# A two-layer gated attention kernel: an earlier identity load, a new order around the first chunk, and paced unused matmuls

**Profiler page.** The page is one execution under the profiler, slowest core; times in us unless marked ns, Lnnn a source line. Parts: engine busy times, 40 slices in busy tenths (PEclk is TensorE's granted clock), DMA queues, the critical chain, the costliest instruction groups (busy, mean ns, idle before and its releaser), DMA issues. The chain is left out here.

```text
span 226.4 us, 4502 instructions; the slowest of 8 cores (222.8 to 226.4 us)
## 1 busy us (share of the span) xinstructions
PE 180.7 (80%) x1622; PEld 123.5 (55%) x1622; DVE 162.1 (72%) x369; ACT 102.6 (45%) x215; POOL 108.4 (48%) x169
## 2 busy tenths in 40 slices
PE   0035198889989788585899798978899999999995
PEld 0011044345354223453676487857778788888884
DVE  6869649986883997998879868676938843446461
ACT  5213136885734879550137496424351532343200
POOL 8686088999532340044213556828821015656300
PEclk9999999998879999769799999999999999999999
DMA  3889986889876002100000000000000010000001
GB/s 96 235 198 228 255 203 158 214 210 262 268 201 39 3 0 56 51 0 0 3 1 1 3 0 0 3 0 0 6 0 0 3 46 3 0 0 4 0 4 46
DMA packets 15653, 15.85 MB, mean 70 GB/s; under 512 B 2365, under 2 KB 12158, under 8 KB 15630
## 3 DMA queue, kind: packets, MB, share of 16 engines
q1 hardware_dynamic: 12910, 14.37, 25.4%
q10 hardware_dynamic: 2720, 1.18, 2.1%
HBM read 11.74 MB, written 0.59 MB: 54 GB/s over the span
## 5 line engine op out<-in xcount | busy, mean ns | idle before, releaser
L556 DVE TENSOR_REDUCE neg_max<-bank 128x4 f32<-128x1024 f32 x32 | 37.6, 1221 | 10.7 <-PE bank L581 10.6
L581 PE MATMUL bank<-pack 64*128 64x256 bf16 x256 | 25.4, 308 | 21.9 <-DMA pack<-early 14.0
L484 ACT ACTIVATE probs<-bank 128x512 f32<-128x512 f32 x64 | 35.0, 598 | 16.6 <-PE bank L581 15.6
L1668 PE MATMUL bank<-probs,halves 128*128 128x256 bf16 x336 | 39.8, 273 | 0.3 <-DVE probs L1260 0.3
L1668 PEld LDWEIGHTS bank<-probs,halves 128*128 128x128 bf16 x336 | 32.4, 98 | 4.8 <-DVE probs L1260 0.6
L581 PEld LDWEIGHTS bank<-pack 64*128 64x128 bf16 x256 | 10.3, 99 | 40.6 <-DMA pack<-early 14.5
L1668 PE MATMUL bank<-early,halves 128*128 128x256 bf16 x216 | 27.3, 273 | 2.7 <-DVE probs L1260 2.6
L1260 DVE TENSOR_TENSOR probs<-probs,bank 128x256 f32<-128x256 f32 x28 | 11.7, 419 | 21.3 <-ACT probs L1047 10.4
L1668 PEld LDWEIGHTS bank<-early,halves 128*128 128x128 bf16 x216 | 19.5, 98 | 8.2 <-DVE probs L1260 4.3
L943 POOL TENSOR_TENSOR first<-probs,early 128x256 f32<-128x256 f32 x14 | 12.3, 883 | 23.6 <-DVE probs L1260 12.6
L1047 ACT ACTIVATE probs<-bank 128x256 f32<-128x256 f32 x28 | 10.7, 384 | 27.3 <-PE bank L1668 26.0
(11 more groups left out here) (225 smaller groups left out, 320.1 us busy)
## 6 DMA issues: line engine op xcount, KB each, us to landing
first<-in_L_ffn_w_dram SPq DMA_DIRECT2D x8, 256.0 KB, 6.9
pack<-early SPq DMA_DIRECT2D x31, 64.0 KB, 3.3
first<-in_L_ffn_W_dram SPq DMA_DIRECT2D x8, 224.0 KB, 5.0
spare<-in_L_ffn_B_dram SPq DMA_DIRECT2D x8, 224.0 KB, 3.9
first<-in_L_ffn_A_dram SPq DMA_DIRECT2D x5, 256.0 KB, 3.9
pack<-early ACTq DMA_DIRECT2D x17, 64.0 KB, 5.4
rows<-in_rows_dram SPq DMA_DIRECT2D x4, 256.0 KB, 5.2
first<-in_L_ffn_W_dram SPq DMA_DIRECT2D x3, 256.0 KB, 4.3
```

Source lines behind the costliest of these rows:

```text
L484: nc.scalar.activation(probs[:, i % PROBS, :, :].rearrange("p a q -> p (a q)"), s2[:, place_of_head[i] % 3, :], ACT.Exp, scale=SCALE).then ...
L556: nc.vector.tensor_reduce(neg_max[:, T % 2, :, h, :, 0], s1[:, 2 * (n % 2):2 * (n % 2) + 2, :].rearrange("p b (m l) -> p b m l", m=2), AX. ...
L581: return nc.tensor.matmul(out, pack[rows, T, side, h, k * P:(k + 1) * P], pack[rows, T, 1 - side, h, :], start=True, stop=True)
L1668: last = mm(out, lhs[a], rhs[b], start=start and i == k == 0, stop=stop and 3 * i + k == n - 1, skip_group_check=True)
```

**Starting point.**

- time, median of 3 runs: 227.86 us (227.84 to 228.66)
- the profiled execution's own time: 228.11 us
- its span, slowest core: 226.4 us
- PE busy (matmul): 180.7 us, 80%
- DVE busy: 162.1 us, 72%
- ACT busy: 102.6 us, 45%
- POOL busy: 108.4 us, 48%
- DVE row maxima (L556), 32 of 1221 ns: 37.6 us busy, 10.7 us idle before them
- ACT exponentials (L484), 64 of 598 ns: 35.0 us busy, 16.6 us idle before them
- PE matmuls of halves and `early` (L1668), 216 of 273 ns: 2.7 us idle before them, 2.6 of it released by DVE L1260

**Task.**

```python
# x, ctx: (64, 64, 256); per core 8 rows of the batch
x = x + tanh(g_xattn[0]) * cross_attention(layernorm(x), ctx, ctx, gamma)   # 8 heads over channels, softmax
x = x + tanh(g_ffn[0]) * bitlinear_ffn(layernorm(x), w1, w2)                # int8 rows, ternary weights, exact gelu
x = x + tanh(g_xattn[1]) * decayed_summary(layernorm(x), ctx, W_in, b_in, W_out, b_out, gamma, beta)
x = x + tanh(g_ffn[1]) * top2_lora_experts(layernorm(x), Wg, W1, W2, W3, A1, B1, A2, B2, A3, B3)

def cross_attention(q, k, v, gamma):     # (B, 64, 256) split into heads along the 64
    sm = softmax(einsum("bhdq,bhdl->bhql", qh, kh) / sqrt(8))
    return gamma * einsum("bhql,bhdl->bhdq", sm, vh)

def bitlinear_ffn(x, w1, w2):
    h = gelu(bitlinear(x, w1))           # bitlinear: rms norm, row scale 127/absmax, round; weight round(w/mean|w|) in -1..1
    return bitlinear(h, w2)

def decayed_summary(Z, kv, ...):         # scan of kv @ W_in.T + b_in with decay sigmoid(d), @ W_out.T + b_out, mean over time
    return layernorm(Z + summary) * gamma + beta

def top2_lora_experts(x, ...):           # for each of the two best experts e of a token
    x1 = x @ W1.T + (x @ A1[e].T) @ B1[e].T
    x3 = x @ W3.T + (x @ A3[e].T) @ B3[e].T
    x2 = silu(x1) * x3
    out += (x2 @ W2.T + (x2 @ A2[e].T) @ B2[e].T) * rw[e]
```

**Change tried.** Loading and attention: the identity is loaded right behind the input rows instead of behind w2; the copy of the first maxima stands ahead of the absolute sum of w2, and the matmul of the two sums behind the first pairs; the unused matmuls ahead of the first pair are 2, 2, 2, 2, 4, 4 in place of 6, 6, 6; the position sums come in two halves, at the turns of the second and third maxima; the products for the first half's denominators, numerators and factors stand between more pairs.

Middle: the turn of the rounded rows and the up products move ahead by a pair; the last three exponentials follow the first chunk's two Gelus; the low halves of W2 and B2 move into chunk 0's experts, that of B3 behind the scaling of the hidden rows; the second half's numerator copy and factor scaling go from VectorE to ScalarE, and its inversion to a later place; unused matmuls stand in smaller groups, behind waits of their own.

```diff
@@ sync @@
             for T in range(2, TILES):
                 load_rows(T)
+            sp.dma_start(ident[:, :], t["ident_dram"]).then_inc(sem("ident_in"), 16)
             load_part(sp, 0, 1, "hi")
...
             load("w2")
-            sp.dma_start(ident[:, :], t["ident_dram"]).then_inc(sem("ident_in"), 16)
@@ scalar @@
             normalize(3)
+            copy_maxima(0)
             absolute_sum(1)
-            copy_maxima(0)
-            totals_turned()
...
+                    if i == 1:
+                        totals_turned()
...
-            exponentials(0, HEADS_ALL)
+            exponentials(0, HEADS_ALL - 3)
             load_table(ACT.Gelu)
             act.wait_ge(att("v_copied"), TILES)
             gelu(0, 0)
+            gelu(0, 1)
+            load_table(ACT.Exp)
+            exponentials(HEADS_ALL - 3, HEADS_ALL)
+            square(0, 0)
             copy_pv(2 * TILES - 1)
-            gelu(0, 1)
-            square(0, 0)
             square(0, 1)
             hidden_turned(0, 0)
+            nums_read(1)
             scale_gains()
-            load_table(ACT.Exp)
+            factors_scaled(1)
@@ vector @@
                 low_half("W1")
+                x_turned(0)
                 low_half("W3")
-                x_turned(0)
-                for n in ("B1", "B3", "W2", "B2"):
-                    low_half(n)
+                low_half("B1")
                 hidden_scaled(0, 0)
                 hidden_scaled(0, 1)
-                invert(1)
+                low_half("B3")
                 first_factors(0)
...
                 block_scaled(0)
-                nums_read(1)
+                invert(1)
                 block_added(0)
@@ second_chunk_between @@
+                    if s == 5:
                         first_factors(1)
-                        for j in range(CT):
-                            add_first(1, j)
+                        add_first(1, 0)
+                elif at == 1:
+                    if s == 4:
+                        low_half("W2")
+                    if s == 5:
+                        add_first(1, 1)
                         stats(lambda j: xrow(1, j), 1, 2)
                     if s == 6:
                         plus_summary(1)
+                elif at == 2:
+                    if s == 3:
+                        low_half("B2")
+                    if s == 6:
                         stats(lambda j: d4s[1][:, j, :], 1, 3)
@@ pairs @@
-                    if n == -2:
+                    if n == 1:
                         totals()
-                    if -4 < n < 0:
-                        t["busy"](s2[:, 2, 0:D], 6, pack[:, 0, 1, 0, 0:P], pack[:, 0, 1, 0, :])
+                    if -6 <= n < 0:
+                        t["busy"](s2[:, 2, 0:D], 2 if n < -2 else 4, pack[:, 0, 1, 0, 0:P], pack[:, 0, 1, 0, :])
@@ tensor @@
             pairs(-LEAD, 19)
-            turn_dens(0)
+            turn_dens(0, (0, 1))
             pairs(19, 20)
+            turn_dens(0, (2, 3))
+            pairs(20, 21)
             turn_nums(0, 0)
-            pairs(20, 21)
+            pairs(21, 22)
             turn_nums(0, 1)
-            pairs(21, 22)
+            pairs(22, 23)
             turn_factors(0)
+            pairs(23, 24)
             sums_in(t["bank"][:, 6, 0:2 * NB])
-            pairs(22, 27)
+            pairs(24, 28)
             sums_out(t["bank"][0:NB, 6, D:2 * D])
-            pairs(27, 31)
+            pairs(28, 30)
             turn_xq(0)
-            pairs(31, 32)
+            pairs(30, 31)
...
             up(0, 0)
             up(0, 1)
-            pairs(32, 34)
-            turn_dens(1)
-            busy(6)
+            pairs(31, 34)
+            pe.wait_ge(att("exp_done"), HEADS_ALL)
+            busy(5, 1)
+            turn_dens(1, (0, 1))
+            busy(3)
+            turn_dens(1, (2, 3))
+            turn_nums(1, 0)
             turn_hidden(0, 0)
-            turn_nums(1, 0)
-            turn_hidden(0, 1)
+            turn_nums(1, 1)
             pe.wait_ge(prep("ternary"), 2)
             second_product(0, 0)
+            turn_hidden(0, 1)
+            busy(6)
             second_product(0, 1)
-            turn_nums(1, 1)
+            busy(13)
+            need(pe, "ys", 0, 1)
+            busy(8)
+            need(pe, "mv", 0, 3)
+            busy(18)
             turn_factors(1)
-            need(pe, "mv", 0, 3)
-            busy(24)
+            need(pe, "mv", 0, 4)
+            busy(12)
             turn_z(0)
```

More of the change, by code:

```diff
@@ L69 @@
 HIGH_POOL = ("A1", "A3", "W1", "W3", "B1", "B3", "B2", "W2", "A2")
-LOW_DVE = ("A1", "A3", "W1", "W3", "B1", "B3", "W2", "B2", "A2")
+LOW_DVE = ("A1", "A3", "W1", "W3", "B1", "B3", "A2", "B2", "W2")
 BF16_ONES = struct.unpack("<f", struct.pack("<I", 0x3F803F80))[0]
@@ L163, in wait_for_place @@
                     pe.wait_ge(sem("neg_rows"), k + 1)
-                    if k == 2:
-                        pe.wait_ge(prep("sums_sb"), 1)
+                    if k in (1, 2):
+                        pe.wait_ge(prep("kvsT"), k)
         def split(eng, ops, T, k, src, rest, name):
@@ L302, in sync @@
             sp.dma_start(t["WgT"][:, :, :], t["Wg_dram"]).then_inc(prep("in_last_layer"), 16)
-            sp.wait_ge(prep("sums_sb"), 3)
+            sp.wait_ge(prep("sums_sb"), 2)
             sp.dma_start(t["summ_dram"], t["summ"][0:NB, :].unsqueeze(1).to_broadcast([NB, HEADS, D])
@@ L408, in copy_maxima @@
                 nc.scalar.copy(neg_rows[:, T % 2, :], s2[0:64, place, 0:64].bitcast(BF16)).then_inc(sem("neg_rows"), 1)
+                if T in (1, 2):
+                    nc.scalar.copy(t["kvsT"][:, T - 1, :], s2[:, place, 64:64 + NB]).then_inc(prep("kvsT"), 1)
                 load_maxima(T)
@@ L419, in states_out @@
                 act.wait_ge(prep("bcol_s"), 1)
-                act.wait_ge(prep("sums_ps"), 2)
+                act.wait_ge(prep("sums_ps"), 1)
                 for m in range(2):
@@ L429, in totals_turned, with nums_read, factors_scaled @@
                 nc.scalar.copy(t["total"][:, :], t["bank"][:, 3, 480:482]).then_inc(prep("total"), 1)
+            def nums_read(j):
+                act.wait_ge(sem("turned"), 2 * j + 1)
+                act.wait_ge(sem("x_done"), j)
+                nc.scalar.copy(ratio, nums[j]).then_inc(sem("ratio"), 1)
+            def factors_scaled(j):
+                act.wait_ge(sem("inverse"), 2 * j + 1)
+                src = inverse[:, :].rearrange("p (c h) -> p c h", h=HEADS).unsqueeze(2).to_broadcast([P, 8, DH, HEADS])
+                nc.scalar.activation(recip.rearrange("p (c d h) -> p c d h", d=DH, h=HEADS), src, ACT.Identity,
+                                     scale=t["gain0"][:, :]).then_inc(sem("inverse"), 1)
             def summary_out():
-                act.wait_ge(prep("sums_ps"), 3)
+                act.wait_ge(prep("sums_ps"), 2)
                 nc.scalar.copy(t["summ"][0:NB, :], t["bank"][0:NB, 6, D:2 * D]).then_inc(prep("sums_sb"), 1)
-            def kvs_turned():
-                act.wait_ge(prep("sums_ps"), 1)
-                nc.scalar.copy(t["kvsT"][:, :, :].rearrange("p m b -> p (m b)"), s2[:, place_of_maxima[2] % 3, 64:64 + 2 * NB]).then_inc(prep("sums_sb"), 1)
             def absolute_sum(j):
@@ L485, in exponentials @@
                                          s2[:, place_of_head[i] % 3, :], ACT.Exp, scale=SCALE).then_inc(sem("exp_done"), 1)
-                    if i == 26:
-                        kvs_turned()
-                    if i == 42:
+                    if i == 1:
+                        totals_turned()
+                    if i == 46:
                         scaled_bias()
-                    if i == 45:
+                    if i == 49:
                         states_out()
-                    if i == 56:
+                    if i == 58:
                         summary_out()
@@ L497, in exponentials @@
                         copy_pv((i - 11) // 8)
-            return exponentials, copy_pv
+            return exponentials, copy_pv, nums_read, factors_scaled
         def vector(dve):
@@ L512, in invert @@
             def invert(j):
-                dve.wait_ge(sem("dens"), j + 1)
+                dve.wait_ge(sem("dens"), 2 * j + 2)
                 nc.vector.reciprocal(inverse[:, :], dens[j]).then_inc(sem("inverse"), 1)
-                dve.wait_ge(sem("inverse"), 2 * j + 1)
+                if j:
+                    return
+                dve.wait_ge(sem("inverse"), 1)
                 src = inverse[:, :].rearrange("p (c h) -> p c h", h=HEADS).unsqueeze(2).to_broadcast([P, 8, DH, HEADS])
@@ L616, in turn_maxima @@
                 place = place_of_maxima[T] % 3
-                if T == 2:
-                    t["position_sums"](s2[:, place, 64:64 + 2 * NB])
+                if T in (1, 2):
+                    t["position_sums"](s2[:, place, 64:64 + NB], T - 1)
                 pe.wait_ge(sem("neg_parts"), 4 * T + 4)
@@ L666, in pairs, with turn_dens @@
                         turn_maxima(T)
-            def turn_dens(j):
```

(65 more changed lines are left out.)

**Predicted.** Two waits at the start and one order of work in the middle decide, the end being a matmul chain that shifts along; -4.4 - 0.5 + 0.5 - 0.3 + 0.3 = -4.4 gives 223.5 us, range 221.0 to 226.6.

**After the run.** The edit cost 0.67% of the run time.

| | before | changed |
|---|---|---|
| median of 20 runs each | 228.75 us | 230.54 us |
| ratio changed to before, 95% interval | | 1.0067 (1.0036 to 1.0099) |
| profiled execution: span of the slowest core | 226.4 us | 227.8 us |
| profiled execution: spans of all cores | 222.8 to 226.4 us | 220.9 to 227.8 us |

The change makes the kernel about 1.5 us slower (0.67% of 228.75).

What follows compares the result with a forecast made beforehand.

Steps and rivals of the forecast that it cites:

- The start: First maxima: with the identity early, their copy right behind the normalization at 25.48 instead of 29.88, 4.4 us gained.
- The waits named: At the start: GpSimd's 7.21 us for the identity, and ScalarE's copy at 29.88 behind the absolute sum of w2.
- the exponentials hang on it: At the start: the exponentials depend on the copy of the first maxima, so its 4.4 us counted as gain.
- Spreading the products over more pairs: Attention: products of the first half's denominators spread over more pairs, some 0.5 us saved.
- The middle: Scaling starts at once, but TensorE's transposes follow work needing the late exponentials, about 97.7: 0.5 us lost; clock wins 0.3.
- the paced matmuls keep the clock up: In the middle: unused matmuls hold TensorE's clock, worth about 0.3 us in the small products.
- The experts: First chunk: about 2.7 us of low halves among VectorE's gates, mostly regained by splitting the second chunk's additions; 0.3 us lost.
- The strongest way to the slower side: Start's gain lost, late exponentials and low halves cost 1.5 us: 229.4 us; slower was given 0.08.
- the late planes: Slower case, start: planes of the third and fourth tiles and position weights land no earlier, so the start's gain is lost.
- the expert part: Slower case: the low halves, together with the late exponentials, cost 1.5 us.

**Why the prediction was wrong.**

The prediction was 223.5 us, a gain of 4.4; the kernel took 230.54 and lost 1.5. The main cause is the clock of TensorE. At the start the scores that the exponentials wait for now come before TensorE holds its full speed, and in the middle it stands idle for 3.5 us; in both places the chain of dependent work runs at 1.2 GHz. With 30 unused matmuls put into the idle stretch in the middle, and nothing else changed, the kernel took 225.36 us, 4.8 us less by the ratios to the kernel before. With 12 more ahead of the first scores as well it took 223.25 us. Against the kernel before, the profile of the changed one is 1.2 us later on the mean of the cores at the second tile's copy of maxima, wins 0.6 us up to the last values, loses 0.5 from there to the end of the first chunk's second product, and wins 0.5 in the experts.

- The start was to give 4.4 us, the time by which the copy of the first maxima moves ahead. The waits named were the right ones, and both went: the copy runs 3.2 us earlier on the mean of the cores (25.4 against 28.6), 4.4 being the figure of one core. The step that failed is "the exponentials hang on it", as a gain that is carried through. They also hang on the DMA of the copied maxima, which now takes 6.3 us from copy to first exponential on the mean (before 5.6) and 8.6 on the slowest core, so 2.5 us arrive at the first exponential; on core 0, whose rows the prediction had read, 4.7 us did arrive. All of it was lost by the second tile, where the stretch took 3.7 us more on the mean. Of that about 1.0 us is the first half of the position sums, which the change moves there and takes out of a later place, and about 0.6 the matmul of the totals, which the prediction moved behind the first pairs at no cost. The other 2 us are the low clock: 8 scores took 1.03 us in place of 0.61, and 12 more unused matmuls ahead of them took 2.4 us out of the same stretch of the changed kernel (9.6 to 7.2 us). With the start part of the change alone (the identity, the copy, the totals and the unused matmuls ahead of the first pair) the kernel took 231.4 us, where the kernel before took 228.7; with the 12 matmuls as well, 227.6.
- Spreading the products over more pairs was to give 0.5 us, and seems to have given more. In the changed kernel with ScalarE's order put back the stretch from the second tile's copy to the last values is 44.5 us on the mean against 47.5 before. About 1 us of those 3.0 is the first half of the position sums that moved out of it, so about 2 us are left, from the spreading and the earlier up products together; no run tells the two apart. TensorE's clock held at 1.00 between 50 and 70 us on every core of the changed kernel, where on six of the eight before it read 0.83 or less over 50 to 60 us, 60 to 70 us or both, so part of the 2 us is clock again.
- The middle was to lose 0.5 us for the order, and win 0.3 as "the paced matmuls keep the clock up". The order was read rightly: scaling starts at once, and the denominators, which need the last exponentials, stand ahead of the transposes; these were put at 97.7 us on the time base of before, some 5 us less with the gains ahead of them, and ran at 98.08 on the slowest core and at 91.97 on the one that kept its clock. What failed is the clock. The prediction did not look at how long TensorE would wait for the deferred exponentials. Behind two Gelus of 1.05 us each, a table load of 1.28 and the exponentials, that was 3.5 us, and the matmuls meant to hold the clock stood behind the wait. The clock then read 0.50, and from the last values to the last addition six of eight cores took 14.6 to 15.7 us in place of 10.3. Before, the same stretch took 13.9 us with the clock at 0.62 and 0.53 (core 0, 92 to 96 and 96 to 100 us); the new order could have been 3.6 us faster there, which it was on core 6 only. Not all of these 3.6 us would have been a gain, as the last values themselves come later when the exponentials wait for the Gelus: 46.9 us after the second copy of maxima, against 44.5 with ScalarE's order put back. With that order alone put back the kernel took 226.45 us, 3.9 less than with the change.
- The experts were to lose 0.3 us and won 0.5 (from the turn of z to the end 113.9 us against 114.5, the same on all cores to 0.2). The two low halves among VectorE's gates seem to cost less than the split of the second chunk's additions gave; no run separates them.

The strongest way to the slower side was named as a start that brings nothing and a middle that costs 1.5 us, 229.4 us. Its first half came true, for another reason than the late planes it gave, so it is luck that its time lies near the measured one; the expert part played no part in the loss. The Trainium skill, page "TensorE: Matmul & The Clock Gate", section "What's actually happening", says that "the default state is throttled, and activity releases the throttle". The traces agree for most cores: core 3 idle for 3.5 us and then at 0.50, and all eight cores at full clock there when the idle stretch is filled. Core 6 was idle for as long and kept its clock.

What is not settled: why the start part alone costs 2.4 us (0.2 to 4.6) in the kernel before, when on the mean its second copy of maxima is only 0.35 us later. In its profile the two slowest cores also took 117.5 us from the turn of z to the end where the others took 114.5, and the slowest had its clock at 0.66 between 110 and 120 us; with the wait filled two other cores took 117.5 as well. Whether the earlier start brings that about was not tried.

**What to carry to other kernels.**

Before a dependent piece of work is put behind another engine's detour, work out from the rows how long TensorE will stand idle for it, and what small serial products come next: here 3.5 us of idleness cost 4.3 to 5.4 us in the products behind it on six of eight cores. Unused matmuls that are to hold the clock belong into the wait, before the semaphore that ends it, and not behind it: 8 behind the wait did not hold it, 30 in it did. A piece of work that is moved ahead can also arrive before TensorE is at full speed, and then loses there what it won. A wait that is cut at its head is moved to the next link (here the identity gave way to the DMA of the maxima), and on many cores the gain is that of the slowest one, so read all of them before the sum is made.

**What the runs showed of the hardware.**

The same program in the same execution kept its clock on one core, lost it for about 3 us on a second (core 5) and for 10 to 14 us on six, after the same idle time (3.52 or 3.53 us ahead of the last values on all eight): 220.9 us against 224.4 to 227.8 on the six. In the changed kernel with the identity and the rest of the start put back as before, all eight cores stood idle for 3.5 us there and all eight lost the clock. Whether a wait of this length costs anything differs from core to core, and the kernel's time is that of the slowest.

The granted clock in a window can read 1.00 where matmuls run at half speed. In the kernel before with the start part of the change alone core 7 needed 1.04 us for 8 scores from 35.45 on, twice as long per matmul as its own at 41.56, and its window there reads

```profile
36.00:38.00 2.00, 2.00 (x20) 0.65 (x17) 1.42 (x2) 1.09 (x2) 0.00 (x0) 1.00 0.86 211
```

so early in a kernel the lengths of equal matmuls are the surer sign. The core whose mean clock reads 1.000 in the changed kernel (core 6) also took 1.03 or 1.04 us for 8 scores in its first four pairs, and 0.61 later.
